# A recurrence kernel on one core: the same instructions in another sequence on VectorE, ScalarE and TensorE

**Trace summary.** One profiled execution on the slowest core, in us unless ns is written; L12 is line 12 of the kernel. 1 busy time (PEld: TensorE's weight loads), 2 busy tenths in 40 slices (PEclk: granted clock), 3 DMA queues, 4 the chain that ended last, 5 costly groups with the idle time before them and its releaser, 6 DMA issues.

```text
span 186.0 us, 3101 instructions
## 1 busy us (share of the span) xinstructions
PE 174.2 (94%) x1155; PEld 156.2 (84%) x1155; DVE 134.5 (72%) x291; ACT 120.1 (65%) x244; POOL 24.4 (13%) x28
## 2 busy tenths in 40 slices
PE   6599999799999999998999999999999999999790
PEld 6478788678888888887899999999999999999680
DVE  0045396799999999999999999999999591400041
ACT  5319997999998998755431574756655656463350
POOL 1000000000200103231022012220222211222000
PEclk9999999999999999999999999999999999999999
DMA  4996351240230144999140347174651736625444
GB/s 104 234 247 167 100 125 36 77 115 0 55 63 0 34 78 85 184 183 197 31 62 0 56 74 155 20 150 60 121 108 19 154 56 107 122 37 133 59 112 113
DMA packets 12910, 17.83 MB, mean 96 GB/s; under 512 B 2080, under 2 KB 10720, under 8 KB 12896
## 3 DMA queue, kind: packets, MB, share of 16 engines
q0 software_dynamic: 4960, 7.87, 25.6%
q1 hardware_dynamic: 6848, 9.77, 21.0%
q10 hardware_dynamic: 1088, 0.00, 0.3%
HBM read 5.57 MB, written 4.19 MB: 53 GB/s over the span
## 4 chain that ended last, share of the span: by engine, by line
PE 32%; issue 30%; DVE 12%; ACT 8%; POOL 7%; DMA 6%; SPq 1%; POOLq 0%; DVEq 0%
PE ps L1086 8%; POOL den L261 7%; PE ps L944 6%; PE ps L950 5%; PE ps L946 5%; PE ps L1065 4%; DMA h_t<-in_L_cond_W_i 3%; DMA den<-h_t 3%; DVE suf L472 3%; PE ps L935 3%; ACT den L304 2%; ACT q_s L296 1%; ACT L301 1%; DVE q_s L454 1%; DVE den L433 1%
## 5 line engine op out<-in xcount | busy, mean ns | idle before, releaser
L1086 PE MATMUL ps<-h_t,wh_f 128*128 128x128 f32 x504 | 72.5, 282 | 0.4 <-ACT h_t L332 0.4
L1086 PEld LDWEIGHTS ps<-h_t,wh_f 128*128 128x128 f32 x504 | 63.8, 191 | 3.1 <-ACT h_t L332 1.3
L332 ACT ACTIVATE h_t<-ps,bias 128x64 f32<-128x64 f32 x112 | 32.8, 314 | 37.9 <-PE ps L1086 34.4
L944 PE MATMUL ps<-x_hi,wt_lo 128*128 128x512 f32 x96 | 38.2, 398 | 0.0
L946 PE MATMUL ps<-x_hi,wt_hi 128*128 128x512 f32 x96 | 37.5, 390 | 0.0
L950 PE MATMUL ps<-x_lo,wt_hi 128*128 128x512 f32 x96 | 29.7, 391 | 0.0
L261 POOL DMA_DIRECT2D den<-h_t x14 | 16.7, 1195 | 69.2 <-ACT h_t L332 69.2
L944 PEld LDWEIGHTS ps<-x_hi,wt_lo 128*128 128x128 f32 x96 | 18.1, 188 | 4.1 <-issue 0.6
L950 PEld LDWEIGHTS ps<-x_lo,wt_hi 128*128 128x128 f32 x96 | 18.0, 188 | 4.0 <-DVE x_lo L419 0.3
L946 PEld LDWEIGHTS ps<-x_hi,wt_hi 128*128 128x128 f32 x96 | 18.1, 188 | 3.4
L540 DVE SCALAR_TENSOR_TENSOR r_d<-r_d 128x128 f32<-128x128 f32 x64 | 18.2, 285 | 0.4
(11 more groups left out here) (70 smaller groups left out, 233.4 us busy)
## 6 DMA issues: line engine op xcount, KB each, us to landing
x_rows<-in_x SPq DMA_DIRECT2D x16, 256.0 KB, 4.1
x_lo<-x_hi POOLq DMA_DIRECT2D x8, 512.0 KB, 5.2
den<-h_t POOLq DMA_DIRECT2D x14, 256.0 KB, 3.8
out_x<-x_rows SPq DMA_DIRECT2D x14, 256.0 KB, 3.3
out_x<-x_rows SPq DMA_DIRECT2D x2, 192.0 KB, 2.7
h_t<-in_L_cond_W_f SPq DMA_DIRECT2D x1, 256.0 KB, 5.4
h_t<-in_L_cond_W_i SPq DMA_DIRECT2D x1, 256.0 KB, 6.4
h_t<-in_L_cond_W_h SPq DMA_DIRECT2D x1, 256.0 KB, 7.7
```

What stands on the lines that cost most here:

```text
L332: nc.scalar.activation(h, z, ACT.Tanh, bias=bias[:, 3, a:a + 1]).then_inc(h_ready, 1)
L944: last = nc.tensor.matmul(to, w_lo[:, dk, rows], x_hi[:, c, dk], start=dk == 0, stop=False, skip_group_check=True)
L1086: return nc.tensor.matmul(bank[:, :, cols(t // 2)], wh_f[:, dk, a * P:(a + 1) * P], twice, start=False, stop=dk == 1, skip_group_check=True)
```

**Old kernel.**

| what | before |
|---|---|
| median of 3 runs | 187.86 us (187.05 to 189.97) |
| the profiled execution's own time | 187.82 us |
| its span in the profile | 186.0 us |
| granted TensorE clock, mean | 0.999 |
| TensorE matmuls busy | 174.2 us (94%) |
| VectorE busy | 134.5 us (72%) |
| ScalarE busy | 120.1 us (65%) |
| the recurrence's matmuls (L1086) | 504, 72.5 us busy |

**Computes.**

```python
f = sigmoid(x @ W_f.T + b_f); i = sigmoid(x @ W_i.T + b_i)
new = i / (f + i + EPS) * (x @ W_h.T + b_h)
log_cum = cumsum(log(f / (f + i + EPS) + EPS), axis=1)
scaling = exp(log_cum[:, -1:] - padded[:, :-1])      # product of all later ratios
x = x + cumsum(scaling * new, axis=1) + exp(log_cum) * cond[:, None]

xp = x @ Wx + b
for t in range(64):
    h = tanh(xp[:, t] + h @ Wh)                      # h starts as cond
    out[:, t] = x[:, t] + h
```

**Change tried.** Every engine still issues the same instructions; the order of many of them differs. On ScalarE the split of the third chunk of x stands ahead of the first pair of inverses, the first state is set ahead of the second layer's weight, and the load of the sigmoid table that stood first by hand stands ahead of the first tanh. On VectorE denominators, inverses and ratios stand at other places in the suffix chain, and decays, prefixes and products in the second stage are interleaved otherwise. On TensorE transposes of x and of the third weight have moved among the gates, and the tables of the second stage hold other slots; the seventh chunk's out-transposes (the last entry of TRANSPOSES) stand in slots 7, 15, 19 and 23 where they stood in 3, 7, 15 and 19. The diff is cut to the tables, ScalarE, TensorE and three stretches of VectorE.

```diff
         SPLIT_AFTER = [{},
-                       {3: ((2, 0),), 4: ((2, 1),)},
-                       {1: ((3, 0),), 2: ((3, 1),), 7: ((4, 0),)},
-                       {0: ((4, 1),), 6: ((5, 0),), 7: ((5, 1),)},
-                       {6: ((6, 0), (6, 1))},
-                       {4: ((7, 0),)},
-                       {0: ((7, 1),)},
+                       {2: ((2, 0),), 3: ((2, 1),)},
+                       {2: ((3, 0),), 3: ((3, 1),), 7: ((4, 0),)},
+                       {0: ((4, 1),), 7: ((5, 0), (5, 1))},
+                       {7: ((6, 0),)},
+                       {0: ((6, 1),), 4: ((7, 0),), 6: ((7, 1),)},
+                       {},
                        {}]
 
         FIRST_HALF = {0: 1, 3: 3}
...
         OUT_AFTER = [{},
                      {5: ((0, 0), (0, 1))},
-                     {4: ((1, 0),), 5: ((1, 1),)},
-                     {2: ((2, 0),), 4: ((2, 1),)},
-                     {4: ((3, 0),), 5: ((3, 1),)},
-                     {3: ((4, 0),), 5: ((4, 1),)},
-                     {3: ((5, 0),), 5: ((5, 1),)},
-                     {3: ((6, 0),), 4: ((6, 1),)}]
+                     {5: ((1, 0), (1, 1))},
+                     {2: ((2, 0),), 6: ((2, 1),)},
+                     {3: ((3, 0),), 6: ((3, 1),)},
+                     {1: ((4, 0),), 5: ((4, 1),)},
+                     {3: ((5, 0),), 4: ((5, 1),)},
+                     {4: ((6, 0),), 5: ((6, 1),)}]
         STEP_ORDER = (((0, 0), (1, 0), (0, 1), (1, 1)), ((0, 0), (0, 1), (1, 0), (1, 1)))
         TRANSPOSES = [{},
-                      {3: 1, 7: 2, 11: 1, 15: 4},
-                      {3: 1, 7: 3, 11: 3, 16: 1},
-                      {3: 4, 15: 4},
-                      {1: 1, 7: 1, 12: 1, 14: 4, 23: 1},
-                      {1: 1, 7: 1, 13: 1, 15: 1, 16: 2, 19: 2},
-                      {3: 1, 7: 2, 9: 1, 15: 4},
-                      {3: 1, 7: 3, 15: 3, 19: 1}]
-        PIECES = [{27: 6, 31: 2},
-                  {23: 4, 25: 3, 27: 3, 31: 14},
-                  {15: 3, 19: 1, 23: 5, 24: 1, 27: 2, 29: 1, 31: 11},
-                  {7: 3, 11: 2, 12: 1, 15: 3, 19: 1, 23: 3, 27: 1, 28: 1, 31: 9},
-                  {3: 1, 7: 2, 11: 1, 12: 3, 15: 1, 16: 2, 19: 1, 23: 5, 27: 2, 28: 2, 30: 1, 31: 3},
-                  {1: 1, 3: 1, 7: 2, 9: 1, 15: 2, 20: 1, 23: 5, 26: 4, 27: 2, 30: 2, 31: 3},
-                  {7: 4, 9: 3, 12: 1, 15: 1, 19: 1, 23: 3, 27: 2, 28: 3, 29: 2, 31: 4},
+                      {3: 2, 7: 1, 11: 1, 15: 4},
+                      {3: 1, 7: 1, 11: 2, 15: 4},
+                      {1: 1, 3: 3, 15: 2, 23: 1, 27: 1},
+                      {7: 2, 15: 3, 23: 2, 24: 1},
+                      {3: 3, 7: 1, 23: 4},
+                      {7: 3, 15: 5},
+                      {7: 3, 15: 1, 19: 1, 23: 3}]
+        PIECES = [{27: 1, 30: 1, 31: 6},
+                  {19: 2, 23: 6, 24: 1, 25: 2, 27: 2, 31: 11},
+                  {19: 2, 23: 5, 26: 3, 27: 1, 28: 5, 31: 8},
+                  {7: 4, 11: 2, 15: 2, 19: 2, 23: 4, 24: 1, 27: 1, 31: 8},
+                  {3: 2, 5: 1, 7: 1, 9: 2, 13: 2, 15: 2, 19: 2, 23: 2, 27: 2, 28: 1, 31: 7},
+                  {7: 3, 9: 1, 11: 2, 15: 4, 16: 2, 19: 2, 23: 3, 27: 2, 31: 5},
+                  {3: 2, 7: 3, 9: 1, 11: 3, 15: 1, 19: 2, 23: 5, 25: 1, 27: 2, 31: 4},
                   {}]
 
         def before(table, slot):
...
-            nc.scalar.preload_act_table_set("sigmoid_and_others")
             split_x(0)
             split_w(0)
             split_w(1)
             split_x(1)
             sigmoids(0)
+            split_x(2)
             inverses((0,))
-            split_x(2)
             sigmoids(1)
             split_x(3)
             sigmoids(2)
@@ -378,9 +377,9 @@
             inverses((1, 2,))
             sigmoids(3)
             split_w(2)
+            first_state()
+            split_x(5)
             layer1_weight()
-            split_x(5)
-            first_state()
             sigmoids(4)
             split_x(6)
             inverses((3, 4,))
@@ -397,6 +396,7 @@
             move_candidate(3)
             move_candidate(4)
             move_candidate(5)
+            nc.scalar.preload_act_table_set("sigmoid_and_others")
...
             chunk_split(2)
-            i_by_den(0)
             ratio(0)
-            denominator(1)
             suffix(0, 7)
             suffix(0, 6)
             suffix(0, 5)
             chunk_split(3)
             suffix(0, 4)
             suffix(0, 3)
+            suffix(0, 2)
+            denominator(1)
             denominator(2)
-            suffix(0, 2)
+            i_by_den(0)
             suffix(0, 1)
             suffix(0, 0)
             by_suffix(0)
             chunk_split(4)
             ratio(1)
-            ratio(2)
+            i_by_den(1)
+            i_by_den(2)
             suffix(1, 7)
             suffix(1, 6)
+            ratio(2)
             suffix(1, 5)
             suffix(1, 4)
             suffix(1, 3)
             suffix(1, 2)
-            i_by_den(1)
             suffix(1, 1)
+            chunk_split(5)
             suffix(1, 0)
+            suffix(2, 7)
             weight_split(2)
-            chunk_split(5)
             layer1_weight_rest()
+            suffix(2, 6)
+            suffix(2, 5)
             denominator(3)
...
             prefix(0, 1)
             decay(0, 3)
             prefix(0, 2)
+            plus_decay(0, 0)
+            prefix(0, 3)
             decay(0, 4)
-            prefix(0, 3)
-            plus_decay(0, 0)
-            decay(0, 5)
             first_layer(0, 0)
             by_suffix_first(1)
+            decay(0, 5)
+            product_first(1)
             decay(0, 6)
+            prefix(0, 4)
...
-            bias_to_psum(2, 2)
             x1_rest(7, 0)
             x1_rest(7, 1)
+            bias_to_psum(2, 2)
             bias_to_psum(0, 1)
             bias_to_psum(1, 1)
             out_sum_last(0)
+            out_sum_last(1)
             out_sum_first()
-            out_sum_last(1)
             out_sum_last(2)
             out_sum_last(3)
 
@@ -1018,24 +1018,24 @@
...
             gates(0, 1)
+            transpose_x(2)
             gates(1, 0)
-            transpose_x(2)
             gates(1, 1)
             transpose_x(3)
             gates(2, 0)
             gates(2, 1)
             transpose_x(4)
+            gates(3, 0)
+            gates(3, 1)
+            transpose_x(5)
             transpose_w(2)
             transpose_cond()
-            gates(3, 0)
-            transpose_x(5)
-            gates(3, 1)
             gates(4, 0)
             gates(4, 1)
             transpose_x(6)
             candidate(0)
+            gates(5, 0)
             transpose_x(7)
-            gates(5, 0)
             gates(5, 1)
             gates(6, 0)
             gates(6, 1)
```

More of the change, by code:

```diff
@@ L660, in _ @@
             chunk_split(6)
[L661 to L664, removed]
             suffix(2, 4)
@@ L668, in _ @@
             suffix(2, 1)
+            i_by_den(3)
+            i_by_den(4)
+            suffix(2, 0)
             ratio(3)
+            suffix(3, 7)
             ratio(4)
-            suffix(2, 0)
-            by_suffix(1)
-            suffix(3, 7)
             suffix(3, 6)
             suffix(3, 5)
+            by_suffix(1)
             suffix(3, 4)
-            i_by_den(3)
             suffix(3, 3)
@@ L681, in _ @@
             chunk_split(7)
+            denominator(5)
+            denominator(6)
             suffix(3, 0)
             suffix(4, 7)
-            denominator(5)
             suffix(4, 6)
-            denominator(6)
             suffix(4, 5)
@@ L690, in _ @@
             suffix(4, 2)
-            i_by_den(4)
             suffix(4, 1)
@@ L697, in _ @@
             suffix(5, 6)
+            i_by_den(5)
             suffix(5, 5)
-            i_by_den(5)
+            i_by_den(6)
             suffix(5, 4)
             suffix(5, 3)
+            denominator(7)
             suffix(5, 2)
@@ L706, in _ @@
             suffix(6, 6)
-            denominator(7)
             suffix(6, 5)
@@ L710, in _ @@
             suffix(6, 3)
-            i_by_den(6)
+            ratio(7)
             suffix(6, 2)
             suffix(6, 1)
-            ratio(7)
             suffix(6, 0)
-            i_by_den(7)
             suffix(7, 7)
@@ L722, in _ @@
             suffix(7, 2)
+            i_by_den(7)
+            suffix(7, 1)
             by_suffix(6)
-            suffix(7, 1)
             suffix(7, 0)
@@ L733, in _ @@
             prefix(0, 2)
+            plus_decay(0, 0)
+            prefix(0, 3)
             decay(0, 4)
-            prefix(0, 3)
-            plus_decay(0, 0)
-            decay(0, 5)
             first_layer(0, 0)
             by_suffix_first(1)
+            decay(0, 5)
+            product_first(1)
             decay(0, 6)
+            prefix(0, 4)
             moved_product(1)
-            product_first(1)
+            prefix(0, 5)
             decay(0, 7)
-            prefix(0, 4)
+            prefix(0, 6)
             decay(1, 0)
-            prefix(0, 5)
```

(108 more changed lines are left out.)

**Predicted.** It took two dense stages that scarcely overlap, with no instruction dropped, so only waits could pay: 187.9 - 1.2 (first stage) - 1.2 (end) + 0.1 = 185.6 us, recurrence zero, range 183.0 to 187.9 us.

**Outcome.** New time over old: 0.9839, so faster.

The changed kernel took 184.68 us, the median of 4 runs (184.23 to 185.05), against 188.11 us for the kernel before, also of 4 runs; the ratio is 0.9839 with a 95% interval of 0.9814 to 0.9865. One of the four runs before, 189.97 us, fell into a slower state and isn't counted in the ratio, so the two medians divide to a lower figure. The forecast was 185.6 us, between 183.0 and 187.9. The profiled execution took 184.89 us with a span of 183.1 us (before: 187.82 us and 186.0 us).

The account below looks back on a forecast made before the run.

Parts of the forecast that it names:

- the first stage: Until about 85.7 us, gates, candidates and suffix chain: earlier third-chunk split returns nearly all of 1.1 us; 1.2 us with the decay.
- the recurrence: Step-by-step stage after about 85.7 us: redistributed fill keeps the same total, counted as zero, uncertain by 1.5 us either way.
- The end of the kernel: Seventh chunk's first out-transpose moves one step later, removing about 1.2 us of a 1.4 us DMA wait; row copy costs at most 0.2 us.
- one decay less: In the first stage, one decay less ahead of first_layer(0, 0) on VectorE, perhaps 0.2 us gained.
- The slower way that I named: ScalarE splits and row copies wait ahead of a tanh, larger clumps outlast it: 0.5 us in each of seven chunks, 189.1 us.

**Why the prediction held in its total and missed in two of its steps.**

The forecast, 185.6 us from two gains of 1.2 us less 0.1 us, came within 1 us of the measured 184.68 us, but one of those two gains did not exist and a larger one was not seen. That the two errors nearly cancel, 1.5 us too much in the first stage and 2.1 us too little in the recurrence, is luck.

**The main cause.** The second stage gave the time, in two parts. The larger one is the new places of TensorE's other matmuls among the steps: the 56 steps of the recurrence before the last chunk took 80.53 us in place of 82.59 us. In the fourth to the seventh chunk, which give 1.75 us of this, the same 128 other matmuls stand in other slots. Pairs of steps that held 4 to 12 of them now hold 6 to 10, and 14 in place of 39 stand ahead of a step's last product. That their place is the cause is shown: with the projection clumped behind each of these chunks the 56 steps took 86.56 us, and with the new tables and VectorE's new order only behind the sixth chunk's first_layer (185.81 us in all) the four chunks took 43.73 us, as in the whole change (43.68 us; before 45.43 us). How the gain divides is not shown: even counts explain an estimated 0.6 to 0.75 us of it, and the rest goes with the place inside the pair.

The new slots only pay with VectorE's new order: with the tables alone the kernel took 187.80 us (ratio 1.0019, no gain), with VectorE's order of the second stage alone 190.60 us (ratio 1.015), with both and the first stage as before 184.41 us. The other part is the last chunk, where the later out-transposes meet their accumulating DMA instead of waiting for it; put back alone, they made it 185.96 us, 1.3 us more.

**The end of the kernel: right.** I read 1.4 us of waiting for that DMA and a move of one step, and forecast about 1.1 us net. The last chunk went from 9.84 to 8.66 us, 1.18 us less, and with that place undone the kernel took 1.3 us more.

**The first stage: wrong, by its sign.** I forecast 1.2 us: 1.1 us from splitting the third chunk of x ahead of the first table load, logarithm and exponential, as TensorE had waited that long for its remainder, and 0.2 us for one decay less. The first tanh came 0.28 us later. The failed step is "I expect nearly all of this 1.1 us back", and it failed twice. First, the reading: the 1.1 us are two waits, and only one of 0.16 us was for the third chunk; 0.94 us was for the remainder of the fifth, late on VectorE. Second, both waits went and nothing came of it, as ScalarE sets the pace there: it runs with no gap of over 0.2 us from the first sigmoids through that whole block. Whether the split stands before or behind the table load, logarithm and exponential, their sum is the same, and TensorE needs the sigmoids behind all of them next. These started at 23.29 us in place of 22.95 us, in part because the earlier split now waits 0.18 us for its own transposes, and TensorE's next gates at 24.13 in place of 23.86 us. TensorE's waits for sigmoids rose to 1.6 us. With the old first stage put back the kernel took 184.41 us, no more than with the new one. The decay is one less ahead of the first first_layer, as I counted, but that first_layer still ended 0.28 us later with the whole stage.

The table loads are a good part of that block. The Trainium skill, in "ScalarE: Activation LUTs", the section "What ACT_TABLE_LOAD costs", gives 1283 ns for the load and some 1380 ns of drain with it. The load agrees with 1.28 us here. The drain does not show: in the kernel after the split ends at 18.52 us, the load starts at 18.54 us and the logarithm at 19.83 us.

**The recurrence: counted as zero, measured -2.06 us.** I had 0.4 us of named waits for tanh as all that better slots could give. That wait was 0.4 us before and 0.4 us after, and the 2.06 us lie outside the 1.5 us that I allowed either way. Where matmul spans overlap, a TensorE short of work still shows as busy, at 82.2 of 82.6 us in that stretch of the kernel before. The matmuls in it were 679, and 696 in the same stretch (88.0 to 170.6 us) of the kernel after. The price was to be had from the trace, though: a pair of steps with 4 other matmuls lasts 2.45 us, one with 6 about as long, and one with 11 some 3.2 us. In the fourth chunk pairs of 4 and 11 took 5.73 us before; a pair of 7 and one of 8, the same 15 matmuls, take 5.31 us after (2.59 us in the fifth chunk and 2.72 us in the fourth). Pairs of one count still differ by up to 0.3 us (8 others took 2.61 to 2.91 us), so the place inside the pair counts too.

**The slower way that I named.** It had splits and copies on ScalarE waiting for VectorE ahead of a tanh, 0.5 us in each of seven chunks. It happens when one half of the change is made without the other: 3.8 us of such waits with the tables alone, 2.4 us with VectorE's order alone. In the whole change they are 0.6 us, where the kernel before had 0.5 us, as a split and the VectorE work around it moved together.

**What to carry to other kernels.**

In a step-by-step recurrence, count the filler between steps and time the steps: a step up to its latency takes filler for nothing, and one beyond it pays for each, so even filling wins although no wait is named. A matmul behind the last product of a step can hide in the wait for tanh; one between the products delayed the next tanh by 0.1 us here even when the step had little else. A reorder across engines that run in order has to be judged as one; half of it can be slower than none. A wait on an engine that hardly idles is not won back by moving one instruction to its front. And before a total of waits is priced, each wait in it has to be given to its own instruction.

**What the runs showed that I had not expected.**

The new tables alone changed the time by +0.1 us, which is within the noise, and VectorE's order of the second stage alone by +2.9 us; together they brought about -3.3 us. One accumulating DMA took 4.6 to 5.3 us from issue to landing in three kernels with the transposes at the same place, and the wait for it lay between 0.6 and 1.4 us. And TensorE's busy time gave no hint of the largest gain: it is 94% of the span both before and after.
